# Alternate 64-row halves and 1024-column exponentials in an attention stage

**Profiler page.** One profiled execution on the slowest core, in us unless ns is written; L12 is line 12 of the kernel. 1 busy time (PEld: TensorE's weight loads), 2 busy tenths in 40 slices (PEclk: granted clock), 3 DMA queues, 4 the chain that ended last, 5 costly groups with the idle time before them and its releaser, 6 DMA issues. The chain is left out here.

```text
span 2414.6 us, 36647 instructions
## 1 busy us (share of the span) xinstructions
PE 2028.1 (84%) x9480; PEld 1201.7 (50%) x9480; DVE 1877.6 (78%) x3046; ACT 1403.6 (58%) x2516; POOL 628.6 (26%) x643
## 2 busy tenths in 40 slices
PE   6697999999999999955529999999442349999999
PEld 3596233333333333324417777777221327777776
DVE  6202888888888888827449999999499549999998
ACT  3100577777777777731137887788221138877887
POOL 3200000000000000003105555555044014555554
PEclk8798899999999999975559999999776559999999
DMA  7741111111111111122250223320301260322210
GB/s 144 160 107 45 31 34 33 33 29 33 33 32 33 33 32 30 28 52 87 89 151 20 49 59 62 64 55 10 117 24 35 80 165 11 62 63 63 48 45 14
DMA packets 202719, 138.66 MB, mean 57 GB/s; under 512 B 91954, under 2 KB 166468, under 8 KB 202564
## 3 DMA queue, kind: packets, MB, share of 16 engines
q1 hardware_dynamic: 180976, 124.44, 21.7%
q10 hardware_dynamic: 19716, 6.74, 1.3%
q0 software_dynamic: 1920, 6.29, 0.7%
HBM read 107.00 MB, written 30.02 MB: 57 GB/s over the span
## 5 line engine op out<-in xcount | busy, mean ns | idle before, releaser
L711 DVE TENSOR_REDUCE at_qmax<-at_ps_s 128x1 f32<-128x512 f32 x1024 | 635.3, 683 | 111.4 <-PE at_ps_s L759 110.9
L684 ACT ACTIVATE at_probs<-at_ps_st 128x512 f32<-128x512 f32 x1024 | 557.2, 601 | 217.0 <-PE at_ps_st L773 217.0
L1325 POOL TENSOR_TENSOR f_hl<-f_hs,f_hh 128x512 fp32r<-128x512 f32 x288 | 441.2, 1533 | 478.6 <-ACT f_hh L1351 478.6
L1412 DVE TENSOR_TENSOR f_hs<-f_h,f_gb 128x512 f32<-128x512 f32 x512 | 485.7, 978 | 28.3 <-ACT f_h L1357 23.2
L1357 ACT ACTIVATE f_h<-f_psH,f_bfc 128x512 f32<-128x512 f32 x576 | 397.7, 690 | 156.3 <-PE f_psH L1443 153.8
L759 PE MATMUL at_ps_s<-at_ka,at_qa 96*128 96x512 bf16 x1024 | 396.9, 389 | 16.6 <-DMA at_ka<-s_k 13.9
L773 PE MATMUL at_ps_st<-at_qa,at_ka 128*128 128x512 bf16 x1024 | 389.2, 382 | 1.4 <-ACT at_probs L684 1.3
L1351 ACT CAST f_hh<-f_hs 128x512 fp32r<-128x512 f32 x576 | 352.4, 613 | 13.6 <-DVE f_hs L1412 13.6
L1401 DVE TENSOR_TENSOR f_hl<-f_hs,f_hh 128x512 fp32r<-128x512 f32 x288 | 315.6, 1096 | 0.0
L1441 PE MATMUL f_psH<-f_fh,f_wh 128*128 128x512 f32 x576 | 235.0, 408 | 57.2 <-DVE f_wl L1382 29.4
L782 PE MATMUL at_ps_o<-at_probs,at_va 128*9 128x512 f32 x2048 | 267.8, 594 | 2.4 <-ACT at_oT L693 1.3
(11 more groups left out here) (195 smaller groups left out, 2146.1 us busy)
## 6 DMA issues: line engine op xcount, KB each, us to landing
f_gb<-s_gT SPq DMA_DIRECT2D x128, 256.0 KB, 8.9
at_qa<-s_q SPq DMA_DIRECT2D x192, 48.0 KB
at_ka<-s_k SPq DMA_DIRECT2D x192, 48.0 KB
rb_window<-s_table SPq DMA_DIRECT2D x16, 515.5 KB, 4.0
s_fT<-n_fT SPq DMA_DIRECT2D x24, 256.0 KB, 2.1
f_wraw<-in_Wfc SPq DMA_DIRECT2D x8, 576.0 KB, 11.0
f_wraw<-in_Wproj SPq DMA_DIRECT2D x8, 576.0 KB, 10.4
f_f<-s_fT SPq DMA_DIRECT2D x16, 256.0 KB, 6.6
```

What stands on the lines that cost most here:

```text
L684: act.activation(probs[:, pair, j // 2 % 2, ds(j % 2, 512)], ps_st[:, slot(p, j), :], ACT.Exp).then_inc(exp_done, 1)
L711: dve.tensor_reduce(qmax[:, b % 2, u // 2, u % 2:u % 2 + 1], ps_s[:, slot(b, u), :], AX_X, ALU.max).then_inc(max_done, 1)
L1325: pool.tensor_tensor(hl[:, u % SR], hs[:, u % SR], hh[:, u % SR].bitcast(F32), ALU.subtract).then_inc(hl_odd, 1)
L1412: dve.tensor_tensor(hs[:, u % SR], h[:, u % HR], gb[:, p, u // HM], ALU.mult).then_inc(hs_done, 1)
```

**Timings so far.**

| | us |
|---|---|
| median of 3 runs | 2413.01 |
| lowest and highest run | 2412.32, 2413.72 |
| span of the profiled execution | 2414.6 |
| TensorE matmuls busy | 2028.1 (84%) |
| VectorE busy | 1877.6 (78%) |
| ScalarE busy | 1403.6 (58%) |
| row maxima (L711), 1024 reductions | 635.3 busy, 111.4 idle before |
| exponentials (L684), 1024 activations | 557.2 busy, 217.0 idle before |
| score matmuls L759 and L773, 1024 each | 396.9 and 389.2 |
| value matmuls (L782), 2048 | 267.8 |

**Computes.**

```python
qm = q.reshape(d_batch * NB_HEADS, q_len, d_head)
km = k.reshape(d_batch * NB_HEADS, q_len, d_head)
vm = v.reshape(d_batch * NB_HEADS, q_len, d_head)
att = jnp.einsum('nqd,nkd->nqk', qm, km)
att = jax.nn.softmax(att, axis=-1)
...
att_out = jnp.einsum('nqk,nkd->nqd', att + batch_pos, vm)
```

**Patch.** Only six of the nine products of parts are kept as contraction rows (48 rows in place of 72 within 96), and the three maxima rows follow at once (51 rows in place of 128). So a head fits in 64 partitions: `qa` and `ka` have two halves, and heads 0 and 1 of every four lie in rows 0 to 63, heads 2 and 3 in rows 64 to 127. `scores_t` of head n and `scores` of head n + 2 thus read opposite halves. The transposed scores get four PSUM banks, taken two at a time by one activation of 1024 columns; the scores for the maxima get two banks. The zeroing of `qa` and `ka` goes, and the ones come from memory.

```diff
--- before.py
+++ after.py
@@ -507,12 +507,15 @@
 
 
 NPART = 3
-PROWS = 96
-MROW = 96
+TERMS = ((0, 3, 0), (1, 2, 3), (2, 1, 5))
+PROWS = 6 * DH
+MROWS = PROWS + NPART
+HALF = 64
 PW = HT * NG
 CH = 16
 MJ = 6
-RING = 3
+RING = 2
+WIDE = 8
 MCOL = 448
 
 
@@ -523,8 +526,8 @@
 
     with ExitStack() as ctx:
         sc = Scope(nc, ctx, "at")
-        qa = sc.sb("qa", [P, 4, PW], BF16)
-        ka = sc.sb("ka", [P, 4, PW], BF16)
+        qa = sc.sb("qa", [P, 2, PW], BF16)
+        ka = sc.sb("ka", [P, 2, PW], BF16)
         va = sc.sb("va", [P, 4, KT * (DH + 1)])
         probs = sc.sb("probs", [P, KT // 2, 2, PW])
         qmax = sc.sb("qmax", [P, 2, KT, 2])
@@ -539,12 +542,12 @@
         rden = sc.sb("rden", [P, 2, NG])
         bo = sc.sb("bo", [P, 2, D])
         att = sc.sb("att", [P, 2, D])
-        ps_st = sc.ps("ps_st", [P, RING, 512])
+        ps_st = sc.ps("ps_st", [P, 2, 2, 512])
         ps_s = sc.ps("ps_s", [P, RING, 512])
         ps_o = sc.ps("ps_o", [P, 512])
         ps_tok = sc.ps("ps_tok", [P, 512])
 
-        set_done = sc.sem("set_done")
+        ones_in = sc.sem("ones_in")
         zeros_set = sc.sem("zeros_set")
         ps_o_set = sc.sem("ps_o_set")
         const_in = sc.sem("const_in")
@@ -582,17 +585,21 @@
 
             return 2 * i + p // 2 - 1
 
+        def rows_of(b, count, first=0):
+
+            return slice(HALF * (b // 2) + first, HALF * (b // 2) + first + count)
+
         @block.sync
         def _(sp):
             def load_qk(h, b):
-                for z, dst in (("q", qa), ("k", ka)):
-                    rows = s[z][ds(h, 1)]
-                    for a in range(NPART):
-                        if z == "q":
-                            src = rows[:, a].rearrange("o (d g) r -> o d (g r)", d=DH).to_broadcast([NPART, DH, PW])
-                        else:
-                            src = rows.rearrange("o a (d g) r -> (o a) d (g r)", d=DH)
-                        sp.dma_start(dst[32 * a:32 * a + NPART * DH, b, :], src).then_inc(qk_in[b], 16)
+                for a, n, first in TERMS:
+                    to = rows_of(b, n * DH, first * DH)
+                    q_rows = s["q"][ds(h, 1)][:, a].rearrange("o (d g) r -> o d (g r)", d=DH)
+                    sp.dma_start(qa[to, b % 2, :], q_rows.to_broadcast([n, DH, PW]) if n > 1 else
+                                 q_rows.rearrange("o d x -> (o d) x")).then_inc(qk_in[b], 16)
+                    k_rows = s["k"][ds(h, 1)][:, 0:n].rearrange("o a (d g) r -> (o a) d (g r)", d=DH)
+                    sp.dma_start(ka[to, b % 2, :], k_rows if n > 1 else
+                                 k_rows.rearrange("a d x -> (a d) x")).then_inc(qk_in[b], 16)
 
             def load_v(h, b):
                 for half in range(2):
@@ -602,13 +609,15 @@
             def max_rows(h, i, b):
                 sp.wait_ge(mT_done, h + 1)
                 for a in range(NPART):
-                    sp.dma_start(qa[MROW + a:MROW + a + 1, b, :].rearrange("o (t x) -> o t x", t=KT),
+                    sp.dma_start(qa[rows_of(b, 1, PROWS + a), b % 2, :].rearrange("o (t x) -> o t x", t=KT),
                                  mT[ds(a, KT), b % 2, :]).then_inc(max_in[b], 16)
 
-            sp.wait_ge(set_done, 2)
             for h in range(3):
                 load_qk(h, h)
                 load_v(h, h)
+                if h == 0:
+                    for b in range(4):
+                        sp.dma_start(ka[rows_of(b, NPART, PROWS), b % 2, :], w["ones"]).then_inc(ones_in, 16)
             max_rows(0, 0, 0)
 
             def store(i, p):
@@ -676,16 +685,16 @@
             copy_mT(0, 0, 0)
 
             def step(n, i, p):
-                for j in range(CH):
-                    pair = j // 4
-                    act.wait_ge(st_done, CH * n + j + 1)
-                    if j % 4 == 0:
+                for kt in range(KT):
+                    pair = kt // 2
+                    act.wait_ge(st_done, CH * n + 2 * kt + 2)
+                    if kt % 2 == 0:
                         at_least(act, pv_done, 4 * n + pair - 3)
-                    act.activation(probs[:, pair, j // 2 % 2, ds(j % 2, 512)], ps_st[:, slot(p, j), :], ACT.Exp
+                    act.activation(probs[:, pair, kt % 2, :], ps_st[:, kt % 2].rearrange("q c x -> q (c x)"), ACT.Exp
                                    ).then_inc(exp_done, 1)
-                    if j == MJ and (not isinstance(n, int) or n + 1 < HEADS):
+                    if kt == MJ // 2 and (not isinstance(n, int) or n + 1 < HEADS):
                         copy_mT(n + 1, i if p < 3 else i + 1, (p + 1) % 4)
-                    if j == 5 and (not isinstance(n, int) or n > 0):
+                    if kt == 2 and (not isinstance(n, int) or n > 0):
                         prev = (p + 3) % 4
                         act.wait_ge(pv_done, 4 * n)
                         if not isinstance(n, int) or n > 4:
@@ -700,10 +709,6 @@
 
         @block.vector
         def _(dve):
-            dve.memset(qa[:, :, :], 0.0).then_inc(set_done, 1)
-            dve.memset(ka[:, :, :], 0.0).then_inc(set_done, 1)
-            dve.wait_ge(set_done, 2)
-            dve.memset(ka[MROW:MROW + NPART, :, :], 1.0).then_inc(set_done, 1)
             dve.memset(ps_o[:, :], 0.0).then_inc(ps_o_set, 1)
 
             def tile_max(m, b, u):
@@ -756,7 +761,8 @@
             def scores(m, b, u):
 
                 at_least(pe, max_done, slot_free(m, b, u))
-                pe.matmul(ps_s[:, slot(b, u), :], qa[0:PROWS, b, ds(u // 2, P)], ka[0:PROWS, b, ds(u % 2, 512)],
+                pe.matmul(ps_s[:, slot(b, u), :], qa[rows_of(b, PROWS), b % 2, ds(u // 2, P)],
+                          ka[rows_of(b, PROWS), b % 2, ds(u % 2, 512)],
                           start=True, stop=True).then_inc(s_done, 1)
 
             def turn_max(h, b, pairs):
@@ -769,8 +775,10 @@
 
             def scores_t(n, b, j):
 
-                at_least(pe, exp_done, slot_free(n, b, j))
-                pe.matmul(ps_st[:, slot(b, j), :], ka[:, b, ds(j // 2, P)], qa[:, b, ds(j % 2, 512)],
+                if j % 2 == 0:
+                    at_least(pe, exp_done, WIDE * n + j // 2 - (1 if b % 4 + j > 0 else 0))
+                pe.matmul(ps_st[:, j // 2 % 2, j % 2, :], ka[rows_of(b, MROWS), b % 2, ds(j // 2, P)],
+                          qa[rows_of(b, MROWS), b % 2, ds(j % 2, 512)],
                           start=True, stop=True).then_inc(st_done, 1)
 
             def values(b, pair):
@@ -797,7 +805,7 @@
                 if k == KT - 1:
                     last.then_inc(tok_mm, 1)
 
-            pe.wait_ge(set_done, 3)
+            pe.wait_ge(ones_in, 64)
             pe.wait_ge(ps_o_set, 1)
             pe.wait_ge(const_in, 32)
             for m in range(2):
@@ -821,7 +829,7 @@
                         turn_max(n + 1, p + 1, pair_of(i, p) if p % 2 == 0 else pair_of(i, p + 1))
                     if j % 4 == 3:
                         pair = j // 4
-                        at_least(pe, exp_done, CH * n + 4 * pair)
+                        at_least(pe, exp_done, WIDE * n + 2 * pair)
                         if pair > 0:
                             if pair == 1:
                                 pe.wait_ge(v_in[p], 32 * (i + 1))
@@ -835,7 +843,7 @@
                         tokens(pair_of(i, p), (p // 2 + 1) % 2, j - (CH - KT))
 
             rounds(pe, HEADS, 4, step)
-            pe.wait_ge(exp_done, CH * HEADS)
+            pe.wait_ge(exp_done, WIDE * HEADS)
             values(3, 3)
             for k in range(KT):
                 tokens(HEADS // 2 - 1, 1, k)
@@ -1755,6 +1763,7 @@
         "ident": np.eye(P, dtype=np.float32),
         "identb": np.eye(P, dtype=mybir.dt.np(BF16)),
         "sel": _selector(),
+        "ones": np.ones((NPART, PW), mybir.dt.np(BF16)),
         "reverse": np.eye(P, dtype=np.float32)[::-1].copy(),
         "WoT": t(a["L0_attn_a_Wo"].T),
         "W1T": t(a["L0_attn_a_W1"].T),
```

**Forecast.** The prediction took TensorE's in-order stream to bound the kernel where the change acts, with quarters becoming a chain after it. 2413 + 45 (loop) - 5 (stage start) = 2453 us, range 2405 to 2497; slower 0.78.

**Effect.** New time over old: 1.0219, so slower.

The changed kernel takes 2465.41 us (median of four runs, 2462.41 to 2469.68) against 2413.11 us: a ratio of 1.0219, 95% interval 1.0204 to 1.0233. The forecast was 2453 us.

The account below looks back on a forecast made before the run.

Parts of the forecast that it names:

- TensorE's in-order stream: Attention stage: TensorE's issue times, eight score matmuls and the value block, set the 2.83 us period before the change.
- a chain through two row-maximum reductions: Plain quarter with two maxima banks: value block, hand-overs and reductions in series, 3.14 us, 0.31 more than before.
- The overlap of the halves: Score matmuls of two heads in opposite row halves run at once, removing up to 0.9 us from a plain quarter.
- the forecast without overlap: Case where the halves don't overlap: plain quarter 3.26 us, 27.4 us per two heads, about 2495 us in all.
- A quarter with token products: Head's quarter that also runs token products: 3.46 us before; 4.0 us if the halves don't overlap.
- token quarter: Quarter with token products, two per two heads: mixes row tilings and drains between them, about 3.55 us.
- turning quarter: Quarter with the head's turned maxima, two per two heads: hides its transpose in the wait, 3.2 us, no change.
- +45 us to the loop: Attention loop: 26.1 us per two heads against 24.6, over 31 such pairs, +45 us.
- The 5 us that the forecast took off at the stage's start: Start of the stage: two memsets of 1.76 us and their gaps go; may gain 5 us of 10.

**Why the prediction was right.**

**What bounds the kernel before.** The forecast said that TensorE's in-order stream bounds the attention stage. It does: the plain quarter of a head (four pairs of score matmuls and one block of value products) repeats every 2.83 us, the sum of TensorE's own issue times, and TensorE is busy 99.5% of the time from 300 to 1000 us.

**The main cause: two banks for the maxima in place of three.** The forecast said that each quarter would become a chain through two row-maximum reductions, 3.14 us. It measured 3.10: 0.74 us from a reduction's start to the matmul that reuses its bank, 0.60 for the second, 0.32 to the value block, 0.98 for the block, 0.46 until VectorE starts again. Taking one maxima bank from the kernel before, with nothing else changed, made it 2481.8 us for 2409.5, +72 us. Giving the changed kernel three banks each and exponentials 512 wide brought it to 2390.2 us, 1% faster than before; the narrow exponentials alone, with two maxima banks, left it at 2457.4. So the whole loss, and more, hangs on that bank.

**The overlap of the halves.** The forecast expected the two heads' score matmuls to run at once; they start within 10 ns of each other. It took up to 0.9 us off TensorE's own sum in a plain quarter, but only 0.12 off the chain (3.26 us without the overlap, 3.14 with it). Measured was 0.18: with every head in one half, and the rows padded with zeros so that the clock stays high, a plain quarter took 3.28 us against 3.10. That kernel took 2487 us (one run; the forecast without overlap was 2495) against 2465, and the loop alone 845.2 us against 814.9: the overlap is worth 30 us in the loop. The two times are only 22 us apart because the changed kernel alone pays for a low clock in the last two heads (12.7 us), and the padded one alone for zeroing its tables (5.6 us). A quarter with token products was put at 4.0 us without the overlap and took 3.5: on 96 and 128 rows the step to the token product took 0.22 us and the step back 0.14. With three maxima banks the halves and what else the change brings are worth 19 us (2390.2 against 2409.5); there plain quarters take 2.50 to 2.53 us and VectorE is their limit, with thirteen reductions in a row without a gap.

**The turning and the token quarters.** Two of a pair's eight quarters also transpose a head's maxima (turning), two bring the result to token order (token). The token quarter was given 3.55 us and took 3.57: between two tilings each step takes 0.32 us to the token product and 0.33 back, 0.65 in all, where before it took 0.22, 0.14 and 0.21 for the pair's second matmul, 0.57. (The Trainium skill, "TensorEngine Tiling (Array Packing)", Tiling Modes, says that changing the tiling mode drains the engine; the 0.32 and 0.33 us for 0.22 and 0.14 agree with that.) The turning quarter was given 3.2 and took 3.35; the missing part is a wait of 0.17 us and a late start for ScalarE's copy, which stands behind a 1024-column exponential. With the exponentials narrow again the quarter took 3.19.

**The sum.** The forecast gave +45 us to the loop (26.1 us for two heads against 24.6), and +45.3 was measured between the second head's maxima and the last. Both terms were about 0.3 us too low (26.37 and 24.89 in the stretches read), so the error cancels; nothing in the forecast provided for that. The 5 us that the forecast took off at the stage's start, for the memsets that go, did not come: 0.8 did. TensorE started 3.5 us earlier (233.07 for 236.58), but the 32 reductions of the first two heads, with two banks at the low clock (0.50), took 22.0 us for 19.3.

**The term that was missing.** The last two heads have no maxima ahead, so their score matmuls run alone, on 51 rows instead of 128. The granted clock fell to 0.50 (1.2 GHz) there, and the tail took 39.7 us for 27.5. With partner matmuls in the other half, whose results nobody reads, the clock stayed at 1.00 (2.4 GHz) and the tail took 29.0 us; with the lone matmuls padded to 128 rows it stayed at 1.00 too, and the tail took 27.0. So the forecast left out 12 us in the tail and promised 4 too many at the start. The measured time is only 12 above it because the rest of the program, which the forecast took as unchanged, came out shorter: by 9.9 us in the two traces, and by some 4 to judge by the medians.

Exponentials of 1024 columns saved ScalarE 39 us of busy time, and none of it showed: ScalarE is not on the chain.

**What to carry to other kernels.**

A ring of buffers is sized by the longest block that the in-order producer puts between two fills, and not by the consumer's mean speed: here, with the third bank gone, the value block of 0.98 us stood in series with two hand-overs. So before trading a buffer, write one period as a chain (reuse, fill, hand-over, block) and compare it with the engine sums; an overlap gained on the producer is worth only what of it lies on that chain. And a wider instruction on an engine that has slack can still delay its neighbours, since small copies queue behind it: here the copy of the old result, and with it a value block by 0.17 us.

**What the runs showed of the hardware.**

TensorE's clock did not follow busy time. With score matmuls of 48 and 51 rows one after another in the same half, TensorE was busy 100% from 256 to 1750 us, and the granted clock stayed at 0.50 (1.2 GHz): 3151 us. With the same instructions on 96 and 128 rows, half or more of them zeros, it was 1.00 (2.4 GHz) from 300 to 1000 us: 2487 us. With 48 and 51 rows in opposite halves, two at a time, it was also 1.00 there, at 87% busy time. Where the partners ended (1070.8), it was 1.00 to 1076, 0.58 from 1076 to 1082 and 0.50 after that, with TensorE busy 100% from 1076 to 1090. The Trainium skill, "TensorE: Matmul & The Clock Gate", Part 1, puts the fast clock down to how busy the engine has been; by that alone the run at 100% should have been fast, and the measurement decides. What in the lone matmuls of few rows keeps the clock low was not tried.
